# Half-strip count matrices in the two halves of one buffer, made while layer 0 is summed

## What was changed

The matrix of one half strip (448 columns, in 12 batches of eight windows) is the new unit of building. Only the half (0, 0) is built ahead of layer 0. In layer 0 the eleven half strips are summed one after the other out of the two halves of `ring`, where they were built, and while one is summed the next one is built; each is also stored in HBM for the later layers. Batches take turns with the chunks of the dense product by fixed shares (`PE_SHARE`, `DVE_SHARE`); VectorE makes two batches ahead of the gates. Batches use the PSUM banks of the gates. The one-hot tiles move out of the scratch that the gathers use, so GpSimd no longer waits for the last batch before layer 0's gathers. The weight bounds are computed ahead of the first batch, and the node degrees in layers 1 and 2. Strip 6 has 62 of its 512 columns in a buffer of their own, so its sums take a second, narrow matmul for each operand.

```diff
-BW = 10
-BPS = WPS // BW
+BW = 8
 SIDE = 512
-BUILD = ((1, BPS), (2, BPS), (3, BPS), (4, BPS), (6, -(-SIDE // (BW * WIN))), (0, BPS))
-BATCHES = sum(b for _, b in BUILD)
+HALF_WINDOWS = WPS // 2
+SECOND = HALF_WINDOWS - 2
+MORE_WINDOWS = 14
+HALVES = tuple((strip, b) for strip in range(5) for b in range(2)) + ((6, 0),)
+
+def batches_of(u):
+    strip, b = HALVES[u]
+    ranges = [(SECOND, WPS)] if b else [(0, HALF_WINDOWS)]
+    if strip == 6:
+        ranges.append((HALF_WINDOWS, HALF_WINDOWS + MORE_WINDOWS))
+    return [(u, strip, w0, w, min(BW, w1 - w), w1 - w0) for w0, w1 in ranges for w in range(w0, w1, BW)]
+
+BATCHES = [batch for u in range(len(HALVES)) for batch in batches_of(u)]
+BUILT = [sum(batch[0] <= u for batch in BATCHES) for u in range(len(HALVES))]
+PE_SHARE, DVE_SHARE = (0, 3, 2, 3, 2, 2, 0), (0, 3, 2, 3, 2, 0, 0)
+AHEAD = 2
...
+FIRST = {}
+for k in range(5):
+    FIRST[2 * k + 1] = [(0, "sums_a", k), (0, "gates0", k)]
+    FIRST[2 * k + 2] = [(0, "sums_b", k), (0, "gates1", k), (3 if k < 4 else 2, "rows", k)]
+FIRST[10] += [(2, "sums", 5), (2, "gates0", 5), (4, "gates1", 5), (6, "rows", 5)]
...
-        def built(k):
-            buffer = arena if k % 2 == 0 else ring
-            return buffer[:, 0:SB // 4]
+        def half_counts(u):
+            n = PAIRS * SPAN_OF_HALF // 2
+            return ring[:, u % 2 * n:(u % 2 + 1) * n].bitcast(i16).rearrange("p (q d) -> p q d", q=PAIRS)
...
+        def ring_free(engine, u):
+            if u >= 2:
+                engine.wait_ge(kept[u % 2], 16 * (u // 2))
+                engine.wait_ge(s["sums" if u % 2 else "sums0"], u // 2)
...
@@ gpsimd
             pool.wait_ge(s["idx_set"], 2)
-            pool.wait_ge(s["counts_ps"], BATCHES)
-            pool.wait_ge(s["hot_set"], 2 * BATCHES)
...
@@ scalar
+            def evict(n):
+                u, _, w0, w, count, _ = BATCHES[n]
+                counts = half_counts(u) if w0 < HALF_WINDOWS else ring_more[:, :, :]
+                d = (w - w0) * WIN
+                to = counts[:, :, d:d + count * WIN].rearrange("p q (w r) -> p w q r", r=WIN)
+                of = psG[:, 2 * (n % 2):2 * (n % 2) + 2, :].rearrange("p a (i c) -> p (a i) c", c=P)[:, 0:count, 0:PAIRS * WIN]
+                act.wait_ge(s["counts_ps"], n + 1)
+                if w == w0:
+                    ring_free(act, u)
+                act.activation(to, of.rearrange("p w (q r) -> p w q r", r=WIN), ACT.Copy).then_inc(s["evicted"], 1)
...
@@ vector
+            weight_bounds()
+            h_bound(0, mx[:, 5:6])
             for i, (g0, g1) in enumerate(THIRDS):
+                if i == 1:
+                    h_bound(1, mx_more[:, :])
...
+                    chunk_rows()
...
+            for n in range(BUILT[0]):
+                hot(n)
+                if n == POWERS:
+                    powers()
+                if n >= M0_AT + M0_LAG:
+                    m0_low(n - M0_AT - M0_LAG)
+                if n == FIELDS2:
+                    chunk_fields()
...
+            def leading(u):
+                return range(BUILT[u], BUILT[u] + AHEAD) if u + 1 < len(HALVES) else range(0)
...
-            degrees()
...
+            for u in range(len(HALVES)):
+                for c in range(STRIPS):
+                    todo = stages(0, u, c)
+                    for stage, of, strip in todo:
+                        if c == 0 and stage in ("gates0", "gates1"):
+                            for n in leading(u):
+                                hot(n)
+                        gru(of, strip, stage)
+                    if c == 0 and not todo:
+                        for n in leading(u):
+                            hot(n)
+                    for n in batches_in(u, c, DVE_SHARE):
+                        hot(n)
...
@@ tensor
+            def batch(n):
+                count = BATCHES[n][4]
                 pe.wait_ge(s["hot_set"], 2 * n + 2)
                 if n >= 2:
                     pe.wait_ge(s["evicted"], n - 1)
+                if done["gates"]:
+                    pe.wait_ge(s["rz"], 2 * done["gates"])
+                    pe.wait_ge(s["n_in"], done["gates"])
+                for w in range(count):
+                    last = pe.matmul(psG[:, 2 * (n % 2) + w // 4, (w % 4) * P:(w % 4) * P + PAIRS * WIN], hot_lo[n % 2][:, w // 2, :, w % 2],
...
+            def first_dense(u, c):
+                strip, b = HALVES[u]
+                if c == 0:
+                    pe.wait_ge(s["evicted"], BUILT[u])
...
+                for t in range(2 * CUTS[c], min(2 * CUTS[c + 1], TILES)):
+                    q, r = divmod(t, 2)
+                    for part in range(2):
+                        rows, first, end = m_rows[0][:, t, part, :], t == part == 0, t == TILES - 1 and part == 1
+                        last = pe.matmul(psA[:, b, 0:cut], rows, counts[:, q, skip:skip + cut, r], start=first, stop=end, skip_group_check=True)
+                        if strip == 6:
+                            last = pe.matmul(psA[:, 1, 0:SIDE - cut], rows, more[:, q, 0:SIDE - cut, r], start=first, stop=end, skip_group_check=True)
...
-                        if layer < 7:
+                        if layer == 0:
+                            first_dense(n, c)
+                            for k in batches_in(n, c, PE_SHARE):
+                                batch(k)
+                        elif layer < 7:
                             dense(layer, n, c)
```

More of the change, by code:

```diff
@@ L44, with batches_in @@
 STRIP_UNIT = {strip: n for n, (strip, _) in enumerate(DENSE)}
-TURN = (0, 1, 2, 3, 5, 4, 6)
+HALVES = tuple((strip, b) for strip in range(5) for b in range(2)) + ((6, 0),)
[9 more added lines that the diff above has]
+AHEAD = 2
+def batches_in(u, c, share):
+    if u + 1 >= len(HALVES):
+        return range(0)
+    total, lead = BUILT[u + 1] - BUILT[u], sum(PE_SHARE) - sum(share)
+    marks = [lead + sum(share[:c]), lead + sum(share[:c + 1])]
+    marks = [total - (sum(PE_SHARE) - x) if total > sum(PE_SHARE) and x > lead else x for x in marks]
+    return range(BUILT[u] + marks[0], BUILT[u] + marks[1])
+TURNS = ((0, 1, 2, 3, 4, 5, 6),) + ((0, 1, 2, 3, 5, 4, 6),) * 6
+TURN = TURNS[1]
 GTILES = tuple(range(5 * TPS, 6 * TPS)) + tuple(range(6 * TPS + SIDE // P, TILES))
@@ L86, with units @@
 KINDS = ("gru",) * 4 + ("decode", "mean1", "mean2")
+FIRST = {}
[3 more added lines that the diff above has]
+FIRST[10] += [(2, "sums", 5), (2, "gates0", 5), (4, "gates1", 5), (6, "rows", 5)]
+def units(layer):
+    return len(HALVES) if layer == 0 else UNITS
 def stages(layer, n, c):
+    if layer == 0:
+        return [(stage, 0, strip) for when, stage, strip in FIRST.get(n, ()) if when == c]
     of = layer - 1 if n == 0 else layer
@@ L98, in gather_plan @@
     clock, begun, issued, used, plan = 0.0, 8.0 if layer == 0 else None, [], [], {}
-    for n in range(UNITS):
+    for n in range(units(layer)):
         for c in range(STRIPS):
@@ L109, in gather_plan @@
                 when = max(begun, issued[-1] + GATHER_US if issued else 0.0, used[i + 1 - SLOTS] if i >= SLOTS else 0.0) + GATHER_US
-                if when + LANDING_US > clock and (n, c) != (UNITS - 1, STRIPS - 1):
+                if when + LANDING_US > clock and (n, c) != (units(layer) - 1, STRIPS - 1):
                     break
@@ L355, in _, with half_store @@
                              at_d[group:group + 1].partition_broadcast(NCH)).then_inc(s["starts_in"], 16)
[L357 to L367, removed]
+            def half_store(u):
+                strip, b = HALVES[u]
+                to = A_s[strip, :, :].rearrange("p (q d r) -> p q d r", q=PAIRS, r=2)
+                of = half_counts(u).bitcast(u8).rearrange("p q (d r) -> p q d r", r=2)
+                sp.wait_ge(s["evicted"], BUILT[u])
+                if strip == 6:
+                    n = HALF_WINDOWS * WIN
+                    more = ring_more[:, :, :].bitcast(u8).rearrange("p q (d r) -> p q d r", r=2)
+                    sp.dma_start(to[:, :, 0:n, :], of[:, :, 0:n, :]).then_inc(kept[u % 2], 16)
+                    sp.dma_start(to[:, :, n:SIDE, :], more[:, :, 0:SIDE - n, :]).then_inc(kept[u % 2], 16)
+                elif b:
+                    sp.dma_start(to[:, :, H:W, :], of[:, :, SKEW:SKEW + H, :]).then_inc(kept[u % 2], 16)
+                else:
+                    sp.dma_start(to[:, :, 0:H, :], of[:, :, 0:H, :]).then_inc(kept[u % 2], 16)
             def load(layer, n, c):
@@ L383, in hot_load, with tiles_kept @@
                 sp.dma_start(edge_hot[:, j % 2, :], hot_d[j, :, :]).then_inc(edge_hot_in[j % 2], 16)
-            hot_keep(0)
-            for layer in range(7):
+            def tiles_kept(layer, n, c):
+                for j in tile_ends(layer, n, c):
+                    if layer == 0 and j + 1 < GT:
+                        hot_keep(j + 1)
+                    to, tile = divmod(layer * GT + j + 2, GT)
+                    if 0 < to < 7:
+                        hot_load(to, tile, (layer * GT + j + 1) * NCH)
+            half_store(0)
```

(97 more changed lines are left out.)

375 lines of the change are left out of this document (176 added, 199 removed).

## The computation

```python
x = jax.random.normal(..., (6250, 128)); src, dst = randint(..., (100000,), 0, 6250)   # sorted by dst

h = jnp.maximum(x @ enc_w1.T + enc_b1, 0.0) @ enc_w2.T + enc_b2
def step(h, w):                                   # 5 times, w = conv_w[l]
    m = h @ w
    agg = jax.ops.segment_sum(m[src], dst, num_segments=n_nodes)
    gi = agg @ gru_wih.T + gru_bih
    gh = h @ gru_whh.T + gru_bhh
    ir, iz, i_n = jnp.split(gi, 3, axis=1); hr, hz, h_n = jnp.split(gh, 3, axis=1)
    r = jax.nn.sigmoid(ir + hr); z = jax.nn.sigmoid(iz + hz)
    n = jnp.tanh(i_n + r * h_n)
    return (1.0 - z) * n + z * h
h = jnp.maximum(h, 0.0)
x = layernorm(x + sigmoid(jnp.maximum(h @ dec_w1.T + dec_b1, 0.0) @ dec_w2.T + dec_b2))

def layer(h, W, b):                               # twice: (W1, b1), (W2, b2)
    s = jax.ops.segment_sum(h[src], dst, n)
    return relu((h + s / max(degree, 1)) @ W + b)
x = layernorm(x + layer(layer(x, W1, b1), W2, b2))
```

## The kernel as it stood

| | |
|---|---|
| median of three runs | 2385.56 us (2384.36 to 2387.56) |
| the profiled execution, its own time | 2389.68 us |
| its span in the profile | 2387.7 us, 32996 instructions |
| PE busy | 2171.7 us (91%) x13508 |
| DVE busy | 830.2 us (35%) x1532 |
| ACT busy | 493.2 us (21%) x611 |
| POOL busy | 1325.0 us (55%) x1285 |
| chain that ended last, by engine | PE 75%, DVE 9%, POOL 7%, DMA 4%, issue 3%, ACT 1% |

### Its profile

The page is one execution under the profiler, slowest core; times in us unless marked ns, Lnnn a source line. Parts: engine busy times, 40 slices in busy tenths (PEclk is TensorE's granted clock), DMA queues, the critical chain, the costliest instruction groups (busy, mean ns, idle before and its releaser), DMA issues.

```text
span 2387.7 us, 32996 instructions
## 1 busy us (share of the span) xinstructions
PE 2171.7 (91%) x13508; PEld 1366.0 (57%) x13508; DVE 830.2 (35%) x1532; ACT 493.2 (21%) x611; POOL 1325.0 (55%) x1285
## 2 busy tenths in 40 slices
PE   5566799999999999999999999999989999899993
PEld 2455565566656666566665666666655565555552
DVE  4998933333112331123311233233353011112132
ACT  3777411122111221112211122122231000100000
POOL 2000377760777707777077770777700777637773
PEclk8557799999999999999999999999999999999996
DMA  4225565544555455554555545555554665656762
GB/s 122 98 121 214 180 235 165 188 111 164 178 187 189 119 167 176 188 183 126 167 177 189 189 120 167 185 185 181 181 153 137 199 215 182 211 194 220 249 203 66
DMA packets 180956, 410.88 MB, mean 172 GB/s; under 512 B 30319, under 2 KB 114541, under 8 KB 180030
## 3 DMA queue, kind: packets, MB, share of 16 engines
q1 hardware_dynamic: 76294, 276.35, 34.0%
q0 software_dynamic: 41040, 84.20, 12.6%
q10 hardware_dynamic: 63464, 48.15, 6.6%
HBM read 341.15 MB, written 67.44 MB: 171 GB/s over the span
## 4 chain that ended last, share of the span: by engine, by line
PE 75%; DVE 9%; POOL 7%; DMA 4%; issue 3%; ACT 1%; POOLq 0%; ACTq 0%; DVEq 0%
PE banks L1275 53%; POOL scratch L442 7%; PE banks L1358 4%; PE banks L1359 3%; PE banks L1360 3%; DMA scratch<-m_rows,idxT 3%; PE banks L1349 3%; DVE scratch L805 2%; DVE scratch L808 2%; PE banks L1350 2%; PE banks L1389 2%; PE banks L1432 1%; PE banks L1267 1%; DVE scratch L803 1%; PE banks L1242 1%
## 5 line engine op out<-in xcount | busy, mean ns | idle before, releaser
L442 POOL DMA_INDIRECT scratch<-m_rows,idxT x1260 | 1306.5, 1037 | 935.9 <-issue 350.0
L1275 PE MATMUL banks<-ring,parts 128*128 128x448 fp8e3 (+1 forms) x4312 | 851.6, 356 | 5.4 <-ACT arena L645 3.0
L1275 PE MATMUL banks<-ring,arena 128*128 128x448 fp8e3 (+1 forms) x3234 | 640.9, 356 | 9.9 <-DVE arena L1029 9.0
L1275 PEld LDWEIGHTS banks<-ring,parts 128*128 128x128 f16 x4312 | 416.4, 98 | 397.0 <-issue 20.3
L1275 PEld LDWEIGHTS banks<-ring,arena 128*128 128x128 f16 x3234 | 313.1, 98 | 306.5 <-issue 15.6
L1349 PE MATMUL banks<-scratch 128*128 128x128 fp8e3 x1260 | 168.7, 221 | 56.4 <-DMA scratch<-m_rows,idxT 54.8
L1242 PE MATMUL banks<-scratch 128*128 128x125 f16 x1010 | 112.7, 288 | 85.5 <-DVE scratch L808 80.9
L1033 DVE SCALAR_TENSOR_TENSOR arena<-banks,c_hh,arena 128x448 f32<-128x448 f32 x70 | 47.9, 684 | 365.0 <-ACT arena L547 364.8
L1349 PEld LDWEIGHTS banks<-scratch 128*128 128x128 f16 x1260 | 123.2, 98 | 82.2 <-DMA scratch<-m_rows,idxT 61.7
L1350 PE MATMUL banks<-scratch 128*128 128x128 fp8e3 x1260 | 168.9, 221 | 0.0
L547 ACT ACTIVATE arena<-banks,c_gate 128x448 f32<-128x448 f32 x70 | 44.4, 635 | 548.6 <-PE banks L1360 548.6
(11 more groups left out here) (220 smaller groups left out, 1812.4 us busy)
## 6 DMA issues: line engine op xcount, KB each, us to landing
ring<-pair_counts SPq DMA_DIRECT2D x136, 896.0 KB, 4.6
ring<-pair_counts SPq DMA_DIRECT2D x102, 672.0 KB, 4.1
scratch<-m_rows,idxT POOLq DMA_INDIRECT x1260
scratch<-edge_hot SPq DMA_DIRECT2D x60, 288.0 KB
pair_counts<-ring SPq DMA_DIRECT2D x3, 5600.0 KB, 16.6
ring<-pair_counts SPq DMA_DIRECT2D x28, 512.0 KB, 4.1
m_rows<-parts ACTq DMA_DIRECT2D x28, 448.0 KB, 3.3
pair_counts<-arena SPq DMA_DIRECT2D x2, 5600.0 KB, 16.8
```

Of the source, the lines that this page charges most:

```text
L442: pool.indirect_dma_start(edge_rows[:, n % SLOTS, :], None, rows_d[layer % 2], bass.IndirectOffsetOnAxis(ap=idxT[:, i:i + 1], axis=0), bou ...
L1275: return pe.matmul(psA[:, b, 0:width], m_rows[layer % 2][:, t, part, :], pair[:, b * H:b * H + width, r], start=t == part == 0, stop=t == ...
```

## Expected

VectorE was taken to bound the kernel ahead of layer 0, TensorE from there. From 2385.6 us, 170 us for layer 0's earlier start were taken off and 85 us for a longer layer 0 added: 2301 us, range 2270 to 2338.

## Timing with the edit

The edit saved 3.2% of the run time.

The changed kernel takes 2309.76 us (median of four runs, 2306.85 to 2311.6) against 2386.56 us for the kernel before, which has a fourth run here too: a ratio of 0.9678, 95% interval 0.9661 to 0.9695, so 3.2% faster. The forecast was 2301 us, within 2270 to 2338.

A forecast was written before the change was run, and what follows sets the result against it.

The forecast's parts named there:

- Step 1: Ahead of layer 0: 12 of 134 batches stay, so layer 0 starts near 103 us instead of 272.7 us, 170 us less.
- Step 2: TensorE in layer 0: 908 more windows at 0.06 us, 55 us, plus strip 6's narrow matmuls, 5 us; 362 us of work.
- The 5 us for strip 6's narrow matmuls: TensorE in layer 0: strip 6's second, narrow matmuls add 5 us to the 55 us of the other 908 windows.
- Step 3: Layer 0: 25 us added for waits, so it takes about 387 us, 85 us more.
- VectorE's work in layer 0: VectorE in layer 0: 122 batches at 1.35 us, 165 us, beside about 110 us already there, 275 us in all; it fits.
- its worst case: Layer 0: in-order engine turns lock step, over 45 us, TensorE's clock falls, total 2400 us; slower overall given 0.05.
- The strongest way to end slower: VectorE, ScalarE, TensorE turns lock step, each half over 45 us, TensorE's clock falls, total 2400 us; slower overall given 0.05.

## Looking back

### Why the prediction was right, and where its terms were off

**The main cause of the gain is the overlap.** Before, all 101 batches of the count matrix stood ahead of layer 0, at VectorE's pace of 1.65 us each, with TensorE waiting. The change keeps 12 smaller ones there and puts 122 into layer 0, where VectorE was busy only 40% of the time. Layer 0 starts 178.5 us earlier and takes 101.6 us longer. When the 122 batches were put back ahead of layer 0, with all else of the change left in place, layer 0 started at 267.7 us instead of 94.2 us and the kernel took 2400 us, 1.0072 times the kernel before: the early bounds, the late degrees, the gathers that no longer wait for the last batch, and the half strips that are read where they were made give nothing on balance by themselves. (Layer 0 then started 5.0 us earlier than in the kernel before and took 21.5 us longer.)

**Step 1, layer 0 starts 170 us earlier: right, 178.5 us measured.** It was forecast for 103 us and came at 94.2 us. The estimate of 1.35 us for a batch of eight windows was right (one-hots of 0.17, 0.60 and 0.60 us in the chain). The surplus is in what else stands there: the weight bounds and one half of the 6.7 us reduction of the hidden state (3.4 us) now run at 30 to 36 us, when VectorE waited for the edges anyway.

**Step 2, TensorE's own extra work of 60 us: a little high.** The batches' 924 matmuls in layer 0 cost 0.059 us each at full clock (a pair of batches takes 0.94 us), 54.5 us, at the pace that was taken from the gathered matmuls of nearly the same width; the prediction counted 908 windows. The 5 us for strip 6's narrow matmuls were too much: a wide and a narrow one together take 0.218 us (13 pairs in 2.84 us), where one of 512 columns took 0.216 us (44 in 9.51 us). The prediction put the new order of layer 0 at nothing beyond that. With nothing built in it, all batches ahead, it took 323.0 us against 301.5 us before, with 22.6 us instead of 9.3 us of waits for gathered rows. How much of this is in the changed kernel, where those waits are 7.7 us, is not known.

**Step 3, 25 us for waits: the term that was too small, 35 us of waits and some 12 us of clock.** TensorE waited 47.4 us in layer 0 after and 12.4 us before. In addition it was busy 66.9 us longer (357.7 against 290.8 us), 12 us more than the 54.5 us of the batches, at a granted clock of 0.96 instead of 0.98. So the 101.6 us are 54.5 us of new work, 35 us of waits and 12 us that are put down to the clock by subtraction. VectorE's work in layer 0 came near its forecast, 267.7 us for 275 us, but by two misses: the batches added 147 us instead of 165 us, to 121 us instead of 110 us. The prediction named a falling clock only for its worst case. It also gave no thought to the very start of layer 0: ScalarE was held 11.4 us while it issued four row stores, VectorE stood behind it, and TensorE waited 6.8 us at one place. With these stores issued by SyncE instead, layer 0 took 388.8 us and the whole 0.53% less.

**What the waits are made of: two engines that are late together.** Each batch needs one-hots from VectorE, in one of two sets, and a set of PSUM banks that ScalarE has copied out, also one of two. In the changed kernel, in 17 of the 25 waits for a batch, the two end within 0.2 us of each other. So with VectorE's work on the one-hots left out (its semaphores kept) layer 0 fell by only 8.6 us and TensorE still waited 27.7 us for batches: 23.3 us of this ended just behind ScalarE's copy of the batch two before. The expectation that the 36 us would go with the one-hots was wrong for that reason. With two batches a turn in place of up to three the waits were 37.6 us against 35.8 us: now all ended with VectorE's one-hots, ScalarE's copies having ended before, at batches that VectorE reached late in its fixed order. No run relieved both engines at once, so what that would save is open.

**The strongest way to end slower was a real danger.** It was said that turns in lock step with a falling clock could cost the whole gain. With all twelve batches of a half strip behind its last chunk, and nothing else changed, the kernel took 0.9995 of the time of the kernel before: TensorE's idle time in layer 0 rose only from 45 to 64 us, but the granted clock of layer 0 fell from 0.96 to 0.83 and TensorE's busy time rose from 357.7 to 407.7 us for the same instructions. A half strip took 43 us there, near the 45 us that were named for this case, but by the clock more than by engines waiting for one another. So the gain hangs on the batches being spread between chunks of dense matmuls. The forecast gave 0.05 to slower and 0.02 to the same; one outcome cannot show whether these chances were right.

**The forecast sum** was -170 + 85 = -85 us; the traces show -178.5 + 101.6 - 7.1 = -84 us, and the medians -76.8 us. The agreement of the sums is partly luck: start and layer 0 missed by 9 and 17 us in opposite directions. The traces differ by more than the medians as the traced execution of the kernel before, at 2389.68 us, was above all four timed ones and that of the changed kernel, at 2306.85 us, was its fastest. The 7.1 us in the later layers were not forecast: waits for gathered rows in layers 1 to 3 fell from 15.5 to 10.7 us. They may be no effect at all: in the changed kernel and its six variants, which have the same later layers, this part took 1806.3 to 1814.1 us.

### What to carry to other kernels

Where one engine prepares data for another that is idle meanwhile, cut the preparation into pieces that fit between the steps of the first layer in which the preparing engine has time: here 101 batches ahead became 12, and 178 us earlier paid for 102 us longer. Price the pieces on the engine that bounds that layer, then add waits by order and time at the lower clock, not only busy time: VectorE was two thirds busy and still TensorE waited 36 us. Before speeding up the engine that a wait names, look at what else ends just before it: with VectorE's one-hots left out, ScalarE's copies kept TensorE waiting 23.3 us. Spread the pieces between dense matmuls rather than at the end of a unit, and look at the first microseconds of the new stage, where stores, first copies and gathers all start at once.

### What the runs showed of the hardware

- In this layer TensorE's clock cost more than its waits: with all batches of a half strip behind its last chunk, layer 0 had 19 us more idle time, with ten stretches of batches with gaps of 0.3 to 1.1 us between them, and 50 us more busy time for the same instructions, at a granted clock of 0.83 instead of 0.96. In one of these stretches it was 0.63.
- Four DMA issues of ScalarE (448 KB each) held its queue for 11.4 us, beside a store of 2.8 MB that SyncE had just issued. With SyncE issuing the four ahead of the large store, its queue was held for 6.7 us, and ScalarE was free.
- Taking work away can save little. With VectorE's one-hots for the 122 batches left out, layer 0 took 394.5 us, 8.6 us less, as ScalarE's copies of 1.35 us each, two batches back, then ended TensorE's waits. With no building at all in layer 0 it took 365.5 us, 37.6 us less, as 45.3 us of waits for gathered rows came in place of the waits for one-hots, at a granted clock of 0.91.
